# Feeding two up products from the raw sum, and scaling them per token in PSUM, at the turn of two MoE rounds

## The diff under test

In round 1 the accumulated, unnormed sum is transposed straight from `acc`. Its split parts are scaled by the norm's weight, which lies along partitions after the transpose, and feed up(0) and up(1). The per-token factor (`root`) is left out of them; it is laid out as rows by a matmul of the broadcast root with the identity, copied to SBUF, and multiplied into the two up products in PSUM by VectorE (`scale_up`) before bias and split. The normed `state` is made as before, but transposed after the first half of up(1); up(2) and the router take it. The 16 filling matmuls become 3. The order of TensorE in round 1 becomes up(0), roots, up(1), up(2), router products, gate(0), gate(1), up(3), gate(2), where it was router, up(0), router, up(1), gate(0), up(2), gate(1), up(3), gate(2). Round 0 is as before.

```diff
 # ScalarE
+            def raw_high(t):
+                act.wait_ge(xr_mm, t + 1)
+                nc.scalar.activation(xr_hi[:, 0, t * P:t * P + P], raw(t, 0), ACT.Identity, scale=colp[:, BW:BW + 1]).then_inc(xr_act, 1)
+            def root_row(t):
+                act.wait_ge(root_mm, t + 1)
+                nc.scalar.copy(root_rows[:, t * P:t * P + P], ps[:, ROOT_BANKS[t], 0:P]).then_inc(root_act, 1)
...
+                if r:
+                    for t in range(TILES):
+                        raw_high(t)
+                        squares(r - 1, t)
+                    for t in range(TILES):
+                        root_row(t)
                 for t in range(TILES):
                     input_high(r, t)
 # VectorE
+            def raw_high(t):
+                dve.wait_ge(xr_mm, t + 1)
+                nc.vector.tensor_scalar(xr_hi[:, 1, t * P:t * P + P], raw(t, 1), colp[:, BW + 1:BW + 2], None, ALU.mult).then_inc(xr_high, 1)
+            def raw_low(t, c):
+                dve.wait_ge(xr_high if c else xr_act, t + 1)
+                nc.vector.scalar_tensor_tensor(out=xr_lo[:, c, t * P:t * P + P], in0=raw(t, c), scalar=colp[:, BW + c:BW + c + 1],
+                                               in1=f(xr_hi[:, c, t * P:t * P + P]), op0=ALU.mult, op1=ALU.subtract).then_inc(xr_low, 1)
+            def scale_up(r, k):
+                n = UNITS * r + k
+                dve.wait_ge(h_mm, n + 1)
+                if k == 0:
+                    dve.wait_ge(root_act, TILES)
+                both = ps[:, H_BANKS[n % 3], 0:C * TOK].rearrange("p (c n) -> p c n", c=C)
+                nc.vector.tensor_tensor(both, both, root_rows[:].unsqueeze(1).broadcast_to([P, C, TOK]), ALU.mult).then_inc(h_scaled, 1)
...
             for r in range(ROUNDS):
+                if r:
+                    for t in range(TILES):
+                        raw_high(t)
+                        for c in range(C):
+                            raw_low(t, c)
+                    dve.wait_ge(ld_norm, 16)
+                    for t in range(TILES):
+                        normed_state(r, t)
+                    scale_up(r, 0)
                 for t in range(TILES):
                     input_low(r, t)
+                if r:
+                    scale_up(r, 1)
                 h_low(r, 0)
+                if r:
+                    h_low(r, 1)
                 selected(r)
                 for k in range(UNITS):
-                    if k < UNITS - 1 and k != 3:
+                    if k < UNITS - 1 and k != 3 and not unscaled(r, k + 1):
                         h_low(r, k + 1)
 # TensorE
+            def raw_transposes(r, t):
+                pe.wait_ge(y_dve[t], DOWNS * r)
+                for c in range(C):
+                    m = nc.tensor.transpose(raw(t, c), acc[:, t, c * P:c * P + P], ident[:])
+                m.then_inc(xr_mm, 1)
+            def turned_roots(r):
+                for t in range(TILES):
+                    pe.wait_ge(ms_pool, TILES * (r - 1) + t + 1)
+                    if t == 0:
+                        pe.wait_ge(xr_low, C)
+                    nc.tensor.matmul(ps[:, ROOT_BANKS[t], 0:P], root[:, t:t + 1].broadcast_to([P, P]), ident[:],
+                                     start=True, stop=True).then_inc(root_mm, 1)
...
                 if r:
-                    keep_warm(WARM_NORM, H_BANKS[UNITS * r % 3])
+                    keep_warm(WARM_GAP, H_BANKS[UNITS * r % 3])
+                    for t in range(TILES):
+                        raw_transposes(r, t)
+                    up(r, 0)
+                    turned_roots(r)
+                    up(r, 1, [0])
                     for t in range(TILES):
                         input_transposes(r, t)
-                gates_of_high(r, 0)
-                gates_of_low(r, 0)
-                up(r, 0)
-                gates_of_high(r, 1)
-                gates_of_low(r, 1)
+                    up(r, 1, [1])
+                    up(r, 2)
+                    for t in range(TILES):
+                        gates_of_high(r, t)
+                        gates_of_low(r, t)
+                else:
+                    ...
                 for k in range(UNITS):
-                    if k < UNITS - 1:
+                    if k < UNITS - 1 and (r == 0 or k >= UNSCALED):
                         up(r, k + 1)
```

More of the change, by code:

```diff
@@ L79 @@
 BG = BU + C * UNITS
-NCOL = BG + C * UNITS
+BW = BG + C * UNITS
+NCOL = BW + C
 R_RB = 0
@@ L96 @@
 H_BANKS, G_BANKS, D_BANKS, R_BANK = (0, 1, 2), (3, 4), (5, 6), 7
-XS_BANKS = (D_BANKS[0], G_BANKS[1])
+XS_BANKS = ((D_BANKS[0], G_BANKS[1]), (D_BANKS[1], G_BANKS[0]))
+XR_BANKS = ((D_BANKS[0], G_BANKS[1]), (D_BANKS[1], G_BANKS[0]))
+ROOT_BANKS = (D_BANKS[0], G_BANKS[1])
+UNSCALED = 2
 WARM_START, WARM_GAP, WARM_NORM = 22, 3, 16
@@ L256, in build @@
         wT = sb("wT", [P, TOK], F32R)
+        xr_hi = sb("xr_hi", [P, C, TOK], F32R)
+        xr_lo = sb("xr_lo", [P, C, TOK], F32R)
+        root_rows = sb("root_rows", [P, TOK])
         assert place[0] <= end, (place[0], end)
@@ L301, in build @@
         xT_mm, xs_act, xs_dve = (sem(n) for n in ("xT_mm", "xs_act", "xs_dve"))
+        xr_mm, xr_act, xr_high, xr_low, root_mm, root_act, h_scaled = (sem(n) for n in (
+            "xr_mm", "xr_act", "xr_high", "xr_low", "root_mm", "root_act", "h_scaled"))
         h_mm, h_act, h_dve, g_mm, g_act, a_mul, a_sum, a_act, a_dve, a_pool, d_mm = (sem(n) for n in (
@@ L326, in attended, with turned, raw, unscaled @@
             return ps[:, OUT_BANK[t], TOK:TOK + D]
-        def turned(t):
-            return ps[:, XS_BANKS[t], 0:D].rearrange("p (c n) -> p c n", c=C)
+        def turned(r, t):
+            return ps[:, XS_BANKS[r][t], 0:D].rearrange("p (c n) -> p c n", c=C)
+        def raw(t, c):
+            return ps[:, XR_BANKS[t][c], 0:P]
+        def unscaled(r, k):
+            return r > 0 and k < UNSCALED
         def activations(r, k):
@@ L562, in input_high @@
                 act.wait_ge(xT_mm, TILES * r + t + 1)
-                nc.scalar.copy(xT_hi[:, :, t * P:t * P + P], turned(t)).then_inc(xs_act, 1)
+                nc.scalar.copy(xT_hi[:, :, t * P:t * P + P], turned(r, t)).then_inc(xs_act, 1)
             def keep_attended(t):
@@ L572, in after_up @@
                 wait(act, g_mm, n - 1)
-                act.wait_ge(h_mm, n + 1)
+                if unscaled(r, k):
+                    act.wait_ge(h_scaled, k + 1)
+                else:
+                    act.wait_ge(h_mm, n + 1)
                 for c in range(C):
@@ L636, in _ @@
                         sets_high(LATER[k], LATER[k + 1])
-                for t in range(TILES):
-                    squares(r, t)
+            for t in range(TILES):
+                squares(ROUNDS - 1, t)
         @block.vector
@@ L793, in input_low @@
                 dve.wait_ge(xs_act, TILES * r + t + 1)
-                nc.vector.tensor_tensor(xT_lo[:, :, t * P:t * P + P], turned(t), f(xT_hi[:, :, t * P:t * P + P]),
+                nc.vector.tensor_tensor(xT_lo[:, :, t * P:t * P + P], turned(r, t), f(xT_hi[:, :, t * P:t * P + P]),
                                         ALU.subtract).then_inc(xs_dve, 1)
@@ L833, in link, with normed_state @@
                 dve.wait_ge(r_chain, CHAIN * r + step)
+            def raw_high(t):
[5 more added lines that the diff above has]
+                                               in1=f(xr_hi[:, c, t * P:t * P + P]), op0=ALU.mult, op1=ALU.subtract).then_inc(xr_low, 1)
+            def normed_state(r, t):
+                dve.wait_ge(ms_pool, TILES * (r - 1) + t + 1)
+                nc.vector.scalar_tensor_tensor(out=state[:, t, :], in0=acc[:, t, 0:D], scalar=root[:, t:t + 1],
+                                               in1=w_rows[:, (r - 1) * D:r * D], op0=ALU.mult, op1=ALU.mult).then_inc(y_norm, 1)
+            def scale_up(r, k):
[5 more added lines that the diff above has]
+                nc.vector.tensor_tensor(both, both, root_rows[:].unsqueeze(1).broadcast_to([P, C, TOK]), ALU.mult).then_inc(h_scaled, 1)
             def selected(r):
@@ L931, in _ @@
                 accumulate(r, UNITS - 1)
[L932 to L938, removed]
             last = ROUNDS - 1
@@ L1101, in input_transposes @@
                 else:
+                    pe.wait_ge(xr_low, C * TILES)
                     pe.wait_ge(y_norm, TILES * (r - 1) + t + 1)
                 for c in range(C):
-                    m = nc.tensor.transpose(ps[:, XS_BANKS[t], c * P:c * P + P], state[:, t, c * P:c * P + P], ident[:])
+                    m = nc.tensor.transpose(ps[:, XS_BANKS[r][t], c * P:c * P + P], state[:, t, c * P:c * P + P], ident[:])
                 m.then_inc(xT_mm, 1)
+            def raw_transposes(r, t):
[10 more added lines that the diff above has]
+                                     start=True, stop=True).then_inc(root_mm, 1)
             prob_transposes(0)
@@ L1126, in w, with up @@
                 return w_hi[s][:, start:start + P], w_lo[s][:, start:start + P]
-            def up(r, k):
```

(42 more changed lines are left out.)

## What the kernel has to compute

```python
for j in range(2):
    residual = xf
    gate = xf @ router_W[j] + router_b[j]
    ...                                    # top 2 of 6, softmax over the chosen
    h = einsum('nh,ehi->eni', xf, exp_Wup) + exp_bup
    h = silu(einsum('eni,eij->enj', h, exp_Wg) + exp_bg) * h
    eo = einsum('eni,eih->enh', h, exp_Wdown) + exp_bdown
    combined = einsum('ne,enh->nh', weights, eo)
    ...                                    # share_out: two units of the same form
    y = residual + combined + share_out
    xf = y * rsqrt(mean(y * y, -1) + 1e-6) * norm_w[j]
```

## Baseline

| | |
|---|---|
| median of 3 runs | 118.6 us (118.27 to 118.84) |
| profiled execution | 118.71 us, span of its slowest core 116.9 us |
| TensorE matmul busy | 108.9 us, 93% of the span |
| TensorE weight load | 104.9 us, 90% |
| VectorE | 84.3 us, 72% |
| ScalarE | 68.5 us, 59% |
| GpSimd | 47.5 us, 41% |
| granted TensorE clock, all cores | 0.989 to 1.0 of full |
| chain that ended last | PE 72%, DVE 8%, DMA 7%, ACT 4% |

### Its profile

How to read it: one execution, slowest core, us unless ns; L and a number is a source line. 1 busy time by engine, 2 the same in 40 slices (tenths; PEclk the granted TensorE clock), 3 DMA queues, 4 the chain that set the end, 5 groups by cost and what they waited for, 6 DMA issues and landing times.

```text
span 116.9 us, 2316 instructions; the slowest of 8 cores (115.8 to 116.9 us)
## 1 busy us (share of the span) xinstructions
PE 108.9 (93%) x819; PEld 104.9 (90%) x819; DVE 84.3 (72%) x216; ACT 68.5 (59%) x152; POOL 47.5 (41%) x60
## 2 busy tenths in 40 slices
PE   5979899799999999999999999999999999999940
PEld 5958799699988999999999999969999999999930
DVE  0532999856678728969985888763896988588892
ACT  4012547995599778987857646322575754544530
POOL 7542506984099899998314216210000000000220
PEclk9999999999999999999999999999999999999999
DMA  2989999999999300000000000000000000000002
GB/s 52 228 230 284 291 323 290 252 254 296 289 331 330 115 8 0 0 0 6 0 0 0 6 0 0 0 0 0 8 0 0 0 0 6 0 0 3 0 0 90
DMA packets 7077, 10.79 MB, mean 92 GB/s; under 512 B 1029, under 2 KB 2970, under 8 KB 7066
## 3 DMA queue, kind: packets, MB, share of 16 engines
q1 hardware_dynamic: 6922, 10.64, 31.9%
q10 hardware_dynamic: 144, 0.02, 0.1%
HBM read 10.39 MB, written 0.26 MB: 91 GB/s over the span
## 4 chain that ended last, share of the span: by engine, by line
PE 72%; DVE 8%; DMA 7%; ACT 4%; issue 3%; POOL 1%; SPq 1%; POOLq 1%; ACTq 0%; DVEq 0%
PE ps L956 50%; DMA y_raw<-ctxT 7%; PE ps L1036 5%; PE ps L1070 4%; PE ps L976 4%; PE ps L1057 3%; PE ps L1074 2%; PE ps L1017 1%; ACT prob L517 1%; ACT sg L583 1%; PE ps L1213 1%; DVE acc L901 1%; DVE yk L660 1%; DVE ps L813 1%; DVE xT_lo L794 1%
## 5 line engine op out<-in xcount | busy, mean ns | idle before, releaser
L455 POOL TENSOR_TENSOR w_lo<-w_raw,w_hi 128x512 fp32r<-128x512 f32 x22 | 27.8, 1293 | 16.5 <-ACT w_hi L494 16.5
L801 DVE SCALAR_TENSOR_TENSOR h_lo<-ps,colp,h_hi 128x256 fp32r<-128x256 f32 x32 | 14.0, 478 | 8.8 <-ACT h_hi L575 8.7
L583 ACT ACTIVATE sg<-ps,colp 128x256 f32<-128x256 f32 x32 | 13.4, 472 | 7.2 <-PE ps L956 7.0
L575 ACT ACTIVATE h_hi<-ps,colp 128x256 fp32r<-128x256 f32 x32 | 13.5, 474 | 7.0 <-PE ps L956 6.6
L956 PE MATMUL ps<-h_hi,w_hi 128*128 128x256 f32 x64 | 16.9, 287 | 0.1
L956 PE MATMUL ps<-xT_hi,w_hi 128*128 128x256 f32 x64 | 17.0, 287 | 0.0
L956 PE MATMUL ps<-xT_hi,w_lo 128*128 128x256 f32 x64 | 16.7, 283 | 0.0
L956 PE MATMUL ps<-h_hi,w_lo 128*128 128x256 f32 x64 | 16.5, 279 | 0.0
L475 POOL TENSOR_TENSOR a_lo<-aa,a_hi 128x256 fp32r<-128x256 f32 x2 | 1.5, 742 | 33.5 <-ACT a_hi L594 33.4
L956 PE MATMUL ps<-w_hi,a_hi 128*128 128x256 f32 x56 | 14.5, 280 | 0.0
L956 PE MATMUL ps<-w_lo,a_hi 128*128 128x256 f32 x56 | 14.4, 280 | 0.0
(11 more groups left out here) (144 smaller groups left out, 240.3 us busy)
## 6 DMA issues: line engine op xcount, KB each, us to landing
w_raw<-w_ffn SPq DMA_DIRECT2D x22, 256.0 KB, 9.6
y_raw<-ctxT SPq DMA_DIRECT2D x3, 400.0 KB, 9.3
wa<-w_att SPq DMA_DIRECT2D x3, 256.0 KB, 7.0
yn_raw<-ctx SPq DMA_DIRECT2D x1, 672.0 KB, 12.9
yn_raw<-ctx SPq DMA_DIRECT2D x1, 576.0 KB, 12.8
y_raw<-ctxT SPq DMA_DIRECT2D x1, 402.0 KB, 11.0
wa<-w_att SPq DMA_DIRECT2D x1, 320.0 KB, 7.0
x_in<-x SPq DMA_DIRECT2D x1, 256.0 KB, 3.3
```

The costliest lines, as they stand in the source:

```text
L455: nc.gpsimd.tensor_tensor(w_lo[s][:, mat(m)], w_raw[s][:, mat(m)], f(w_hi[s][:, mat(m)]), ALU.subtract).then_inc(w_split_lo[s], 1)
L575: nc.scalar.activation(h_hi[:, n % 2, c, :], ps[:, H_BANKS[n % 3], c * TOK:c * TOK + TOK], ACT.Identity, bias=colp[:, BU + C * k + c:BU + ...
L583: nc.scalar.activation(sg[:, n % 2, c, :], ps[:, G_BANKS[n % 2], c * TOK:c * TOK + TOK], ACT.Silu, bias=colp[:, BG + C * k + c:BG + C * k ...
L801: nc.vector.scalar_tensor_tensor(out=h_lo[:, n % 2, c, :], in0=ps[:, H_BANKS[n % 3], c * TOK:c * TOK + TOK], scalar=colp[:, BU + C * k + c ...
```

## Measured

The edit cost 1.3% of the run time.

| | before | after |
|---|---|---|
| median, measured side by side | 119.03 us (118.27 to 119.67, 6 runs) | 120.73 us (120.14 to 122.63, 6 runs) |
| ratio | | 1.0129, 95% interval 1.0084 to 1.0175 |
| profiled execution | 118.71 us | 120.26 us |
| span of its slowest core | 116.9 us | 118.5 us |
| TensorE matmul busy | 108.9 us | 108.1 us |

The change made the kernel 1.3% slower. The granted clock of all cores is 0.990 to 1.0 after, against 0.989 to 1.0 before, so the clock has no part in it. TensorE is busy 0.8 us less in a span that is 1.6 us longer: it has fewer filling matmuls to run, and is idle for longer.

The account below looks back on a forecast made before the run. TensorE was taken to bound round 1, except for the gap before its first up product. From 76.4, the queue terms put gate 0's end at 83.8 to 84.0, about 0.7 us later, kept to the end: 119.3 us, range 118.3 to 120.4.

Parts of the forecast that it names:

- What was new ahead of gate 0: TensorE's round 1 order: second and third up products and all router products now stand ahead of gate product 0.
- the chain: Round 1, behind gate 0: silu, products, router steps, h_lo and a_lo stay unchanged at 4.35 us, gate 2 starting near 88.3.
- where the loss is kept: From gate 2 on, the remaining TensorE work is the same without idle time, so 0.7 us stays to the end.
- the scaling: VectorE in round 1: two scalings like the 686 ns pass, landing about when gate 0 wants h_lo.
- the length of TensorE's queue up to gate 0's end: TensorE, round 1: gate 0 ends at 83.8 to 84.0 instead of 83.20, called about 0.7 us later.
- round 0's last accumulation to first up: Start of round 1: raw sum ready near 74.8, first up product starts near 76.4 instead of 78.20, 1.8 us earlier.
- three up products and the wait in the first: TensorE ahead of gate 0: three up products of 1.4 us plus 0.2 us waiting for the low halves.
- roots: TensorE ahead of gate 0: two root products, taking 0.5 us.
- transposes of the normed state: TensorE ahead of gate 0: four more transposes, taking 0.6 us.
- router products: TensorE ahead of gate 0: all router products, taking 0.5 us.
- gate 0, to its silu: TensorE, round 1: gate product 0 itself, taking 1.4 us, the last term of the sum.
- the path to the first up product: Raw sum's transposes reach ScalarE about 0.5 us later; two split copies with a square between lead to a start near 76.4.

## Afterwards

### Why the prediction had the direction and missed the size

In this section times are counted on each core from the end of round 0's last accumulation, as medians over the eight cores of a profile. "Gate 0" and "gate 2" are the gate products of units 0 and 2 of round 1; a gate product's silu, on ScalarE, is the first step that takes its result.

**The main cause.** The change puts the third up product ahead of gate 0 in TensorE's queue, and a chain of silu, products, router steps and low parts leads from gate 0 to gate 2. Gate 0's silu starts after 9.38 us instead of 8.09, and gate 2 after 13.71 instead of 12.35; the 1.36 us stay to the end. With only the third up product moved back behind gate 0 in the changed kernel, gate 2 starts after 12.84 us and the time ratio to the kernel before is 1.0065 (1.0023 to 1.0107) instead of 1.0129: 0.87 of the 1.36 us come back. With the two scalings left out as well it is 12.54 us, another 0.30, and 0.19 us remain for the rest of the added work. With only the new order put on the old kernel, and none of the added work or of the early start, gate 2 starts after 14.42 us and the ratio is 1.0144 (1.0057 to 1.023).

**What was new ahead of gate 0.** The prediction named the second and third up products and all router products as standing ahead of gate 0 in the new order, as if all of them were new there. Before, TensorE already ran one tile's router products, the first up product, the other tile's router products and the second up product ahead of gate 0. From the kernel before, slowest core: the end of round 0's accumulation (73.07 + 2.11 = 75.18), the second tile's router products, the second up product, gate 0, and behind it the third up product:

```profile
73.07 2.11 DVE L901 SCALAR_TENSOR_TENSOR acc<-ps,rt_wf,acc 128x256 f32<-128x256 f32 x5
...
79.72 0.28 PE L1207 MATMUL ps<-wr,xT_hi 128*128 128x12 f32 x2
...
80.09 0.36 PE L956 MATMUL ps<-xT_hi,w_hi 128*128 128x256 f32 x1
...
81.60 0.28 PE L956 MATMUL ps<-h_hi,w_hi 128*128 128x256 f32 x1
...
83.02 0.28 PE L956 MATMUL ps<-xT_hi,w_hi 128*128 128x256 f32 x1
```

So against the kernel before, up to gate 0's silu on the slowest cores: the first up product starts 1.57 us sooner (after 1.45 instead of 3.02); the up products take 1.64 us more of the queue (4.67 for three, 3.03 for two); roots and transposes take 0.71; the router products 0.44 (0.81 instead of 0.37, as one tile's ran ahead of the first up product before); gate 0 to its silu 0.06. That is 2.85 - 1.57 = 1.28 us. What the router products' new place costs was not tested by itself.

**Right: the chain and where the loss is kept.** The prediction said that the extra up product done early buys nothing, as gate 2 waits for VectorE's a_lo, the low part of unit 0's activation. Measured: TensorE waits 0.76 us there on the slowest core, and 0.58 us more before the fourth up product. From gate 0's silu to gate 2 it is 4.33 us against 4.26, so the chain is as good as unchanged. From gate 2 to the end it is 29.42 us in both kernels.

**Hidden, and more so than predicted: the scaling.** The two scalings had no term in the sum; it was only said that they land about when gate 0 wants its low part. Without them the changed kernel takes 13.72 us to gate 2, the same as with them: on the slowest core the low part was ready at 82.47, 1.09 us before gate 0's first low pass at 83.56. They are hidden because gate 0 is late. Once the third up product is behind gate 0 again, they cost 0.30 us (12.84 against 12.54).

**Failed: the length of TensorE's queue up to gate 0's end.** The prediction made gate 0 about 0.7 us later (its own sum, 83.8 against 83.20, gives 0.6) and the kernel 119.3 us at most likely, 0.6% slower. Gate 0's silu is 1.29 us later and the kernel 1.3% slower, at 120.73 us, above the predicted range of 118.3 to 120.4. A part of that distance is not the change's: the kernel before ran at 119.03 beside it, 0.43 us above the 118.6 that the sum began with, and 1.0129 times 118.6 would be 120.1, inside the range. The loss itself is over twice the predicted one all the same. The terms, on the slowest core:

| term | predicted | measured |
|---|---|---|
| round 0's last accumulation to first up | 76.4 - 75.18 = 1.22 | 76.82 - 75.37 = 1.45 |
| three up products and the wait in the first | 4.4 | 1.52 + 0.81 + 0.80 + 1.54 = 4.67 |
| roots | 0.5 | 78.70 - 78.34 = 0.36 |
| transposes of the normed state | 0.6 | 79.86 - 79.51 = 0.35 |
| router products | 0.5 | 83.01 - 82.20 = 0.81 |
| gate 0, to its silu | 1.4 | 84.75 - 83.01 = 1.74 |
| sum | 8.62 | 9.38 |

Four terms were too small, by 1.15 us together. Gate 0 (0.34): the 1.4 us in which it occupies the queue were set against a time of before that reached to the last result; before, 83.28 - 81.60 = 1.68 us passed from its first matmul to its silu. The router (0.31): the prediction gives no row for its 0.5 us; one tile's products took 80.09 - 79.72 = 0.37 us before, and both tiles' now stand in the queue. The up products (0.27): two of them took 3.03 us before, 1.5 each and not 1.4. The first up product (0.23) is the next paragraph. Roots and transposes were cheaper than assumed by 0.39 us together, which hid part of the miss.

**Failed: the path to the first up product.** The prediction led it over ScalarE, two split copies with a square between them. ScalarE was done with both at 76.12 + 0.36 = 76.48. The first up product also waits for VectorE's copy of the other half, and the second tile's copy stands behind the first tile's two low parts in VectorE's queue and ends at 76.38 + 0.34 = 76.72, 0.07 us before TensorE's first weight load at 76.79. On all eight cores that gap is 0.07 to 0.08 us, and ScalarE was done 0.31 to 0.32 us before the load, so ScalarE's xr_hi, which the profile names as the releaser, is not what held the product back. The kernel after, slowest core:

```profile
75.45 0.35 DVE L873 TENSOR_SCALAR xr_hi<-ps,colp 128x128 fp32r<-128x128 f32 x1
...
75.86 0.61 DVE L877 SCALAR_TENSOR_TENSOR xr_lo<-ps,colp,xr_hi 128x128 fp32r<-128x128 f32 x2
...
76.12 0.36 ACT L632 ACTIVATE xr_hi<-ps,colp 128x128 fp32r<-128x128 f32 x1
...
76.38 0.34 DVE L873 TENSOR_SCALAR xr_hi<-ps,colp 128x128 fp32r<-128x128 f32 x1
...
76.79 0.19 PEld L1021 LDWEIGHTS ps<-xr_hi,w_hi 128*128 128x128 f32 x1 [1.17 <-ACT xr_hi L632]
```

**What the early start was worth.** It did start the first up product earlier: after 1.45 us, where with the new order alone on the old kernel it was 2.74. Of these 1.29 us, 0.34 are left at gate 0's silu (9.38 against 9.72); roots and transposes take 0.44 us each in the chain between. With the third up product behind gate 0 and the scalings left out, the raw start reached gate 2 after 12.54 us, still 0.19 us after the kernel before. No form of the early start tried here reached gate 2 sooner than the 12.35 us of the kernel before.

### What to carry to other kernels

In an in-order queue, moving work ahead is free only if nothing it passes opens a long chain on other engines: first find which product the next wait depends on (here gate 0, 4.3 us ahead of gate 2's bank), and count everything that now stands ahead of it. List what stood ahead of it before as well, as only the difference counts. When two positions in a schedule are compared, take both from the same event, start to start or result to result, and add small products for every tile. Where a product waits for two engines, work out both paths: a row of the profile names only one of them. Count intervals from a common event on each core: here they repeat within 0.03 us over eight cores, where the spans of one run differ by up to 2.2 us.

### What the runs showed of the hardware

- Two fp32 products of the broadcast per-token root with the identity appear as four matmul records and took 0.36 us of TensorE's queue (78.34 to 78.70), the same as four fp32 transposes of 128 x 128 (79.51 to 79.86, 0.35 us).
- The low part of a 128 x 128 piece costs VectorE 343 ns, where a 128 x 256 pass of the same kind takes 477 ns: half the columns, 72% of the time. Working on the raw sum by tile and half therefore costs more than its columns suggest. From the groups by shape after (count, busy us, mean ns of one, idle before):

```profile
L837 DVE SCALAR_TENSOR_TENSOR h_lo<-ps,colp,h_hi 128x256 fp32r<-128x256 f32 x32 | 14.0, 477 | 6.6 <-ACT h_hi L597 6.6
...
L892 DVE TENSOR_TENSOR ps<-ps,root_rows 128x512 f32<-128x512 f32 x2 | 1.4, 696 | 1.3 <-ACT root_rows L636 1.3
...
L877 DVE SCALAR_TENSOR_TENSOR xr_lo<-ps,colp,xr_hi 128x128 fp32r<-128x128 f32 x4 | 1.2, 343 | 0.1
...
L873 DVE TENSOR_SCALAR xr_hi<-ps,colp 128x128 fp32r<-128x128 f32 x2 | 0.7, 346 | 0.1
```

- With the order alone on the old kernel, VectorE's first product followed the start of gate 0's silu by 1.31 us on all eight cores, against 0.87 before and 0.94 after, with VectorE idle. The trace names no other wait than the silu, which ended 0.48 us before the product on the slowest core (85.74 + 0.84 = 86.58, and 87.06); what took the 0.44 us was not found.
- Three filling matmuls in place of 16, and 0.96 us in which TensorE is idle before the first up product, left the granted clock of the slowest core at 1.00 in every stretch read from 74.6 to 112 us, as in the kernel before.
